# Attention of two layers: one head per row tile and per bank, 64-row tiles for the product with the values, and a two-tensor variance add

**Profile.** The page is one execution under the profiler, slowest core; times in us unless marked ns, Lnnn a source line. Parts: engine busy times, 40 slices in busy tenths (PEclk is TensorE's granted clock), DMA queues, the critical chain, the costliest instruction groups (busy, mean ns, idle before and its releaser), DMA issues. The chain is left out here.

```text
span 2106.0 us, 52874 instructions
## 1 busy us (share of the span) xinstructions
PE 2019.6 (96%) x18448; PEld 1865.0 (89%) x18448; DVE 1486.2 (71%) x3280; ACT 1019.4 (48%) x2122; POOL 609.1 (29%) x656
## 2 busy tenths in 40 slices
PE   7999999899999799999999999999999899999998
PEld 7988888799999699999999999999998788888886
DVE  7999989577777455555555555555555599999998
ACT  6777777455555322322223223222222476776675
POOL 4545555322222011011111111111111344444443
PEclk9999999899999899999999999999999899999999
DMA  3222222433223200111111001110110122112221
GB/s 107 77 68 76 64 74 76 132 101 92 82 85 91 67 24 17 32 31 31 31 31 31 26 19 31 31 31 31 31 31 21 27 63 61 53 53 61 61 61 46
DMA packets 149370, 113.31 MB, mean 54 GB/s; under 512 B 42944, under 2 KB 148800, under 8 KB 149312
## 3 DMA queue, kind: packets, MB, share of 16 engines
q1 hardware_dynamic: 149312, 112.52, 18.3%
HBM read 78.93 MB, written 33.55 MB: 53 GB/s over the span
## 5 line engine op out<-in xcount | busy, mean ns | idle before, releaser
L274 POOL TENSOR_TENSOR ln_rstd<-ln_var_eps,minus_half 128x2 f32<-128x2 f32 x128 | 90.8, 709 | 760.4 <-DVE ln_var_eps L267 759.3
L1723 ACT ACTIVATE l_cat_hi<-banks 128x512 fp32r<-128x512 f32 x128 | 76.5, 598 | 260.2 <-PE banks L1894 260.2
L182 PE MATMUL banks<-ln_hT_hi,square_w_hi_held 128*128 128x256 f32 x512 | 153.2, 299 | 5.1 <-DVE square_w_lo_held L657 3.2
L291 ACT ACTIVATE ln_h<-ln_x,ln_shift,ln_rstd 128x256 f32<-128x256 f32 x256 | 139.1, 591 | 31.5 <-DVE ln_shift L281 26.8
L182 PE MATMUL banks<-ln_hT_hi,l_g_w_hi 128*128 128x256 f32 x512 | 148.8, 291 | 4.1 <-PEq L1992 4.1
L182 PE MATMUL banks<-l_cat_hi,l_aw_hi 128*128 128x256 f32 x512 | 144.5, 282 | 0.0
L183 PE MATMUL banks<-ln_hT_lo,square_w_hi_held 128*128 128x256 f32 x512 | 144.3, 282 | 0.0
L184 PE MATMUL banks<-ln_hT_hi,square_w_lo_held 128*128 128x256 f32 x512 | 144.0, 281 | 0.0
L184 PE MATMUL banks<-ln_hT_hi,l_g_w_lo 128*128 128x256 f32 x512 | 142.6, 278 | 0.0
L183 PE MATMUL banks<-ln_hT_lo,l_g_w_hi 128*128 128x256 f32 x512 | 142.5, 278 | 0.0
L183 PE MATMUL banks<-l_cat_lo,l_aw_hi 128*128 128x256 f32 x512 | 141.6, 277 | 0.0
(11 more groups left out here) (244 smaller groups left out, 6994.1 us busy)
## 6 DMA issues: line engine op xcount, KB each, us to landing
hidden<-y SPq DMA_DIRECT2D x96, 256.0 KB, 2.1
ln_x<-hidden SPq DMA_DIRECT2D x96, 256.0 KB, 2.7
x_res<-hidden SPq DMA_DIRECT2D x96, 256.0 KB, 2.9
ln_x<-x SPq DMA_DIRECT2D x32, 256.0 KB, 2.8
x_res<-x SPq DMA_DIRECT2D x32, 256.0 KB, 3.0
out<-y SPq DMA_DIRECT2D x32, 256.0 KB, 2.1
l_adj_u<-adj SPq DMA_DIRECT2D x96, 16.0 KB, 2.3
l_stage_attnT<-L_attnT SPq DMA_DIRECT2D x4, 256.0 KB, 3.2
```

Of the source, the lines that this page charges most:

```text
L182: nc.tensor.matmul(out, lhs(lh), rhs(rh), start=start, stop=False, skip_group_check=True)
L274: self.nc.gpsimd.tensor_tensor(self.rstd[:, g.slot], self.var_eps[:, g.slot], self.core.minus_half[:, 0:PAIRS], ALU.pow).then_inc(self.rst ...
L291: last = self.nc.scalar.activation(self.h[:, u, p, :], self.x[:, u, p, :], ACT.Relu, bias=self.shift[:, u, p:p + 1], scale=self.rstd[:, u, ...
L1723: nc.scalar.activation(cat_hi[:, h * KC:(h + 1) * KC], halves(B_HP[h]), ACT.Relu).then_inc(cat_hi_ready.sem, 1)
```

**Starting point.**

- median of 3 runs: 2108.97 us (2105.99 to 2110.63)
- the profiled execution: 2107.84 us, span 2106.0 us
- TensorE busy: 2019.6 us (96%)
- VectorE busy: 1486.2 us (71%)
- ScalarE busy: 1019.4 us (48%)
- GpSimd busy: 609.1 us (29%)
- layer 0, 30 to 370 us: TensorE / VectorE / ScalarE / GpSimd: 327.74 / 308.50 / 254.20 / 182.78 us
- layer 1, 400 to 655 us: the same: 255.00 / 190.47 / 137.16 / 62.06 us
- layers 2 and 3, 660 to 1980 us: the same: 1277.26 / 841.91 / 516.50 / 287.95 us

**Task.**

```python
def attention(h, mask, heads):           # layer 0: 8 heads of 32; layer 1: 4 heads of 64
    q, k, v = h @ Wq (+ bq), h @ Wk (+ bk), h @ Wv (+ bv)        # biases in layer 0
    scores = einsum('bhsd,bhtd->bhst', q, k) / sqrt(HD)
    attn = softmax(where(mask, scores, very_negative))           # mask is 64 x 64 of each sequence
    out = einsum('bhst,bhtd->bhsd', attn, v)                     # layer 0: mask = 6 fixed ones, adj | I twice
    return out @ Wo + bo                                         # layer 1: mask = adj for all heads
h = maximum((x - mean(x)) / sqrt(var(x) + 1e-5), 0)
x = x + attention(h, ...)                # layers 2 and 3 are other graph layers of the same size
```

**Patch.** In layers 0 and 1 the keys are copied as they are (`k`, layer 0 by VectorE alone, layer 1 by ScalarE alone), and each head's score product becomes a matmul of its own on its own 32 (layer 0) or 64 rows, into the PSUM bank of its row tile. The value product becomes one matmul per head and sequence on 64 rows, with 32 (layer 0) or 64 output columns of the array. Layer 0 keeps its scores in four half-filled banks, which puts the keys into the bank of the transposed input and the output projection into one of the score banks, with new waits for both. The variance add takes a second tensor and a second operation (a maximum that changes nothing).

```diff
-        nc.vector.tensor_scalar(self.var_eps[:, u], self.mean_var[:, u, :, 1], LN_EPS, None,
-                                ALU.add).then_inc(self.var_eps_ready.sem, 1)
+        var = self.mean_var[:, u, :, 1]
+        nc.vector.scalar_tensor_tensor(out=self.var_eps[:, u], in0=var, scalar=LN_EPS, in1=var, op0=ALU.add,
+                                       op1=ALU.max).then_inc(self.var_eps_ready.sem, 1)
...
-    HH = heads // 2
-    TP = BANK // (heads * S)
-    NT = PAIRS // TP
+    NT = HPC // 2
+    ROWS_OF_TILE = PAIRS * KC * 2
+    BLOCKS = PAIRS * 2
...
-        k_bd = sb("k_bd", [P, 2, KC, NB, HPC, S], F32, MOVED)
-        v_bd = sb("v_bd", [P, 2, PAIRS, 2, HH, 2, VW], F32, HELD if direct else MOVED)
-        shifted = sb("shifted", [P, 2, NT, TP * heads, S])
-        prob = sb("prob", [P, 2, NT, TP * heads, S])
-        smax = sb("smax", [P, 2, NT, TP * heads])
-        probT = sb("probT", [P, 2, NT, TP * HH, P], F32, MOVED if direct else HELD)
-        rz = sb("rz", [P, 2, NT, TP * heads])
+        k = sb("k", [P, 2, KC, TOK], F32, MOVED)
+        v = sb("v", [P, 2, PAIRS, 2, HPC, VW], F32, HELD if direct else MOVED)
+        shifted = sb("shifted", [P, 2, NT, ROWS_OF_TILE, S])
+        prob = sb("prob", [P, 2, NT, ROWS_OF_TILE, S])
+        smax = sb("smax", [P, 2, NT, ROWS_OF_TILE])
+        probT = sb("probT", [P, 2, NT, BLOCKS, P], F32, MOVED if direct else HELD)
+        rz = sb("rz", [P, 2, NT, ROWS_OF_TILE])
         if direct:
...
         B_OT = 6 if direct else 0
-        B_Q, B_K, B_V, B_PROJ = 1, 2, 1, 3
-        B_S, B_O = 4, 6
-        B_PT = [4, 5] if NT == 2 else [5]
+        B_Q, B_K, B_V, B_PROJ = 1, 0 if direct else 2, 1, 3
+        B_S, B_O = 2 if direct else 4, 6
+        B_PT = [4, 5] if direct else [5]
+        W = ROWS_OF_TILE // 2 * S
         w_loaded = core.once("setup_loaded_" + tag)
         hi_split = core.once("setup_hi_" + tag)
         lo_split = core.once("setup_lo_" + tag)
         made = core.once("setup_made_" + tag)
-        MADE = 2 if direct else 4
+
+        def of_tile(t):
+            return ps[:, B_S + 2 * t:B_S + 2 * t + 2, 0:W].rearrange("q a (j t) -> q a j t", t=S)
+
+        def heads_of_v(b, c):
+            return ps[b * S:(b + 1) * S, B_V, :].rearrange("q (p n) -> q p n", p=PAIRS)[
+                :, :, c * P:(c + 1) * P].rearrange("q p (h e) -> q p h e", e=HD)
...
-            nc.gpsimd.memset(k_bd[:], 0.0).then_inc(made.sem, 1)
             if first:
                 pool.wait_ge(core.minus_half_ready.sem, 1)
                 ln.root(pool, g0)
-            nc.gpsimd.memset(v_bd[:], 0.0).then_inc(made.sem, 1)
-            pool.wait_ge(made.sem, 2)
             if not direct:
-                nc.gpsimd.memset(v_bd[0:S, :, :, :, :, 0, HD:VW], 1.0).then_inc(made.sem, 1)
-                nc.gpsimd.memset(v_bd[S:P, :, :, :, :, 1, HD:VW], 1.0).then_inc(made.sem, 1)
-                pool.wait_ge(made.sem, MADE)
+                nc.gpsimd.memset(v[:, :, :, :, :, HD:VW], 1.0).then_inc(made.sem, 1)
...
                 def evacuate_v():
                     after(act, v_in_psum, b1)
                     after(act, oT_in_psum if direct else o_in_psum, b1.back(2))
-                    for par in range(2):
-                        src = ps[0:S, B_V, :].rearrange("q (p j a e) -> q p j a e", p=PAIRS, j=HH, a=2)[:, :, :, par, :]
-                        last = nc.scalar.activation(v_bd[par * S:(par + 1) * S, b1.slot, :, 0, :, par, 0:HD], src, ACT.Copy)
+                    for c in range(KC):
+                        last = nc.scalar.activation(v[c * S:(c + 1) * S, b1.slot, :, 0, :, 0:HD], heads_of_v(0, c), ACT.Copy)
                     last.then_inc(v_act_ready.sem, 1)
...
-                    for hp in range(HPC // 2):
-                        r0 = hp * HD
-                        for c in range(KC):
-                            src = ps[r0:r0 + HD, B_K, c * TOK:(c + 1) * TOK].rearrange("p (b t) -> p b t", b=NB)
-                            dst = k_bd[r0:r0 + HD, b1.slot, c, :, hp, :]
-                            if bk is not None:
-                                last = nc.scalar.activation(dst, src, ACT.Identity, bias=b_col[r0:r0 + HD, 1, c:c + 1],
-                                                            scale=1.0)
-                            else:
-                                last = nc.scalar.activation(dst, src, ACT.Copy)
-                    last.then_inc(k_bd_act_ready.sem, 1)
+                    nc.scalar.activation(k[:, b1.slot], ps[:, B_K, :].rearrange("p (c t) -> p c t", c=KC),
+                                         ACT.Copy).then_inc(k_ready.sem, 1)
...
+                    if b1.exists(groups):
+                        after(dve, k_in_psum, b1)
+
+                        after(dve, scores_in_psum, b1.back(2))
+                        for c in range(KC):
+                            last = nc.vector.tensor_scalar(k[:, b1.slot, c], ps[:, B_K, c * TOK:(c + 1) * TOK],
+                                                           b_col[:, 1, c:c + 1], None, ALU.add)
+                        last.then_inc(k_ready.sem, 1)
                 else:
...
-                    after(dve, k_in_psum, b1)
-
-                    after(dve, scores_in_psum, b1.back(2))
-                    for hp in range(HPC // 2, HPC):
-                        r0 = hp * HD
-                        src = ps[r0:r0 + HD, B_K, :].rearrange("p (c b t) -> p c b t", c=KC, b=NB)
-                        dst = k_bd[r0:r0 + HD, b1.slot, :, :, hp, :]
-                        for c in range(KC):
-                            if bk is not None:
-                                last = nc.vector.tensor_scalar(dst[:, c], src[:, c], b_col[r0:r0 + HD, 1, c:c + 1], None, ALU.add)
-                            else:
-                                last = nc.vector.tensor_copy(dst[:, c], src[:, c])
-                    last.then_inc(k_bd_dve_ready.sem, 1)
                     after(dve, v_in_psum, b1)
                     after(dve, oT_in_psum if direct else o_in_psum, b1.back(2))
-                    for par in range(2):
-                        src = ps[S:P, B_V, :].rearrange("q (p j a e) -> q p j a e", p=PAIRS, j=HH, a=2)[:, :, :, par, :]
-                        last = nc.vector.tensor_copy(v_bd[par * S:(par + 1) * S, b1.slot, :, 1, :, par, 0:HD], src)
+                    for c in range(KC):
+                        last = nc.vector.tensor_copy(v[c * S:(c + 1) * S, b1.slot, :, 1, :, 0:HD], heads_of_v(1, c))
                     last.then_inc(v_dve_ready.sem, 1)
...
+                def mask_bank(hp):
+
+                    u, bank = c2.slot, B_S + hp
+                    rows_of_mask = mask[:, u].unsqueeze(2).to_broadcast([P, PAIRS, KC, S])
+                    for r in halves_of_rows:
+                        out = ps[r, bank, 0:W]
+                        if static_mask is None:
+                            nc.tensor.matmul(out, ident_bf[:, r], rows_of_mask, start=True, stop=False, skip_group_check=True)
+                            continue
+                        fixed = static_mask[:].rearrange("q (h t) -> q h t", t=S)
+                        both = hp + HPC < fixed.shape[1]
+                        if both:
+                            nc.tensor.matmul(out, ident_bf[:, r],
+                                             fixed[:, hp::HPC].unsqueeze(1).to_broadcast([P, PAIRS, KC, S]),
+                                             start=True, stop=False, skip_group_check=True)
+                        else:
+                            of_chunk = out.rearrange("q (p c t) -> q p c t", p=PAIRS, c=KC)
+                            nc.tensor.matmul(of_chunk[:, :, 0], ident_bf[:, r],
+                                             fixed[:, hp].unsqueeze(1).to_broadcast([P, PAIRS, S]),
+                                             start=True, stop=False, skip_group_check=True)
+                            nc.tensor.matmul(of_chunk[:, :, 1], ident_bf[:, r], mask[:, u],
+                                             start=False, stop=False, skip_group_check=True)
+
                 if c2.exists(groups):
                     u = c2.slot
-                    for t in range(NT):
-
-                        if t == 0:
-                            after(pe, mask_ready, c2)
-                            after(pe, q_ready, c2)
-                            after(pe, k_bd_act_ready, c2)
-                            after(pe, k_bd_dve_ready, c2)
-                        if NT == 2:
-                            after(pe, probT_ready, c2.back(1), t + 1)
-                        else:
-                            after(pe, shifted_ready, c2.back(1))
-                        if static_mask is not None:
-                            w0 = static_mask.shape[1]
-                            for r in halves_of_rows:
-                                nc.tensor.matmul(ps[r, B_S + t, 0:w0], ident_bf[:, r], static_mask[:],
-                                                 start=True, stop=False, skip_group_check=True)
```

(158 more changed lines are left out.)

**Effect.** The edit hardly moved the run time (-0.16%).

The changed kernel takes 2106.12 us (median, 2100.84 to 2111.78), the kernel before 2109.43 us (2105.84 to 2113.55) on the same chips: ratio 0.9984, 95% interval 0.9976 to 0.9992. It is faster, but by 3.3 us (0.16%) where I forecast 54, and outside my range.

The account below looks back on a forecast made before the run. It took layer 0 as bound by TensorE plus waits for scaled weights behind VectorE's chain, layer 1 by TensorE alone. Gains 26 + 19 + 20 less about 11 us made some 54 us: 2055 us, range 2012 to 2100.

Parts of the forecast that it names:

- What bounds layer 0: Layer 0: TensorE fills the 11.5 us step except 0.86 us waits for scaled weights, behind VectorE's chain beginning with the variance add.
- the term for the copies: Layer 0: block-diagonal copies leave VectorE (1.8 us to about 0.9) and ScalarE (1.6 us); neither then bounds the step.
- the term of 26 us that rested on it: Layer 0: variance add falls to some 0.15 us, softmax starts 0.95 us earlier, most waiting goes; 0.8 us x 32.
- TensorE's short matmuls: Layers 0 and 1: short records at an estimated 18 ns; layer 0 saves 0.6 us a step, 19 us over 32 steps.
- I booked 20 us: Layer 1, filled by TensorE alone: products of 0.6 us each, 0.9 us less a step, about 20 us by 32 steps, discounted.
- the dropped zeroing: Layers' starts: no longer zeroing the big tiles gives a few us.
- Later layers: Layers after the changed ones: their adds cost 0.17 us already and gain nothing.
- The rival that I named: Layer 0: records at 30 ns or worse, output projection waits for first shift; loses 0.9 us a step, 2120 us; slower 0.10.

**Why the prediction was wrong.**

**The main cause of the small gain.** In layer 0 each step begins with VectorE's row maxima, and these wait for two things in both kernels. One is the next input load: statistics, variance add, softmax, output sum and store follow each other, the load stands behind the store in the sync engine's queue, and the next statistics wait for the load. The other is GpSimd's subtraction, because a variance add that is held by it ends only with it. In the kernel before it was this hold that set the step, brought about by a load that came just too late for the add to run ahead of the subtraction. The change put 0.86 us of key copies ahead of the output sum, which delays store and load, and the add became 0.8 us shorter on average only because the load was that late: from the start of the statistics to the end of the output sum a step took 7.52 us before and 7.60 us after. So the 0.8 us a step by which TensorE's two products became shorter bought nothing: the step went from 11.40 to 11.36 us, and the wait of the statistics for the load grew from 0.4 to 1.36 us a step. With the store issued one step later, so that the load no longer queues behind a store that waits for its output sum, the load came early and the add ahead of the subtraction; the changed kernel then took 2060.4 us and the kernel before 2085.0 us: the change is worth 24.5 us there and 3 us here.

**What bounds layer 0: right for the kernel before, but the load and the place of the copies were left out.** I wrote that TensorE fills the step except for its waits for the scaled weights, and that a VectorE chain which begins with the held variance add stands ahead of those waits. For the kernel before the runs bear this out: with the variance read by an instruction that is not held, and nothing else changed, the step fell from 11.40 to 10.55 us, TensorE's waits for the scaled weights (11.2 us in 150) went, it was busy 149.5 of 150 us, and the kernel took 2089.6 us, 20.9 us less, where I had booked 26 us for this and the lighter copies together. What failed is the term for the copies. I counted them as load on VectorE and not by their place. In the kernel before they stood behind the output sum, 1.8 us a step that ran while the load was in flight, so that the statistics waited only 5.5 us in 14 waits for it; that short wait I did not follow. Of the copies 0.86 us a step are left, and the change moved them ahead of the output sum, where they delay the store and with it the load.

**The variance add would fall from 1.1 to about 0.15 us by its new form: wrong step, and the term of 26 us that rested on it.** The reading that GpSimd's subtraction holds it was right. The new form does not free it: in the kernel before, with the new form alone, it took 1061 ns and the kernel 2111.3 us, against 2109.0 us. The 291 ns in the changed kernel come from the load, which was so late that the add met only the end of the subtraction. The Trainium skill states in "SBUF — State Buffer", section "Who interferes with whom", that a VectorE instruction with two SBUF inputs contends with a GpSimd instruction that reads SBUF. The run agrees, with 1061 ns. The same section says that a reduction on this chip never contends; the run with the variance read through a one-element maximum (which leaves out the 1e-5) agrees, with 155 ns while GpSimd subtracts.

**Keys, load and hold trade against each other.** With the keys alone put back behind the output sum the changed kernel took 2100.6 us: the load came 0.7 us earlier and the hold took all of it, 998 ns instead of 291. The step stayed at 11.33 us. With the hold taken away as well it took 2082.0 us and the step 10.52 us. This is why the earlier load does not show alone: a held add ends with GpSimd's subtraction, and the row maxima begin when the later of the two, load with statistics or subtraction, is over. That the load alone would keep the changed kernel at 11.36 us is not shown, as the hold was not taken out there with the keys in their new place; at 291 ns against 155 ns unheld it had some 0.14 us a step left to give.

**TensorE's short matmuls: the step held, its size in layer 0 was larger, in layer 1 much smaller.** I estimated 18 ns between records (an fp32 matmul of these products shows as two) and 0.6 us less a step in layer 0; by my own rows, 3.31 us in sum against twice 1.2 us, it should have been 0.9 us less, and at 30 ns 0.5 us more, not 0.9. The records start about 11 and 13 ns apart. From the value product's start to the first query matmul two neighbouring steps took 3.27 and 3.56 us before, 2.39 and 2.87 us after, 0.79 us less on average. With the store one step later in both kernels, TensorE is nearly full in both, and the steps of 9.89 and 10.53 us differ by 0.64 us: there the gain is paid out. In layer 1, where TensorE was busy all of 150 us before, I booked 20 us and the trace shows 7.2 us (281.9 to 274.7 us between the same stores): the stretch went from 2.19 to 1.96 us. Both products take 0.70 us instead of 1.1, but a gap of 0.19 to 0.30 us follows one of them in each step looked at, which the profile puts down to issue, and the mask matmuls stand 0.34 us ahead of the scores where it was 0.21. What the gaps are was not tried.

**The rest.** The turn to layer 1 gave 3.6 us, of the size I had booked for the dropped zeroing (how much of it is the zeroing was not tried). Later layers: their adds did not change, as said. The rival that I named, records no faster than 30 ns, did not happen; the new wait of the output projection for the first shift did (6.4 us in 13 steps). It is nearly gone (0.3 us) where the keys stand behind the output sum and the variance is not held; what it costs by itself was not tried.

**What to carry to other kernels.**

Before booking a gain on the busiest engine, follow the ring once around the step, through the DMA queue's order: a load that is issued behind a store inherits everything that the store waits for. A wait of 0.3 us for it is worth a look even where another wait seems to set the step: here it decided whether the variance add came ahead of GpSimd's subtraction or under it. Give each copy its place and not only its length: here the copies between the output sum and the next statistics ran while the load was in flight, and the same work ahead of the output sum delayed the load. A small VectorE instruction that takes the time of the GpSimd instruction beside it is held, and its cure is another moment or an instruction that is seen not to be held (here the one-element reduction, not the two-tensor form).

**What the runs showed of the hardware.**

- Short matmuls on separate tiles start closer than the 18 ns that I had estimated. In layer 0's scores 64 records on eight tiles of 32 x 64 took 0.91 us with the last one about 0.22 us long, so (0.91 - 0.22) / 63 = 11 ns apart, at a granted clock of 1.00; the value product's 64 on tiles of 64 x 32 are 13.3 ns apart, where 32 on tiles of 128 x 64 had been 30 ns apart. The Trainium skill gives each matmul some 60 cycles of overhead ("TensorEngine Tiling (Array Packing)", section "Instruction Overhead"), which is 25 ns at 2.4 GHz as an estimate. Counted by record, the trace shows about half of it between starts, and there the measurement decides; counted by the program's matmuls, of two records each, it shows 22 and 27 ns, about the same.
- A hold by GpSimd depends on the order to a few tenths of a microsecond: the same one-tensor add took 1102 ns on average where it came just behind the start of the subtraction (209.85 and 209.76 us in one step), and 170 ns where it came ahead of it. With an instruction in its place that is not held, layer 0's step in the kernel before was 10.55 us instead of 11.40.
- In the kernel before the load was issued 0.43 us after the store in two of the unrolled steps at the start (49.09 and 49.52 us in one) and 0.65 and 1.02 us after it in the loop (205.17 and 205.82, 216.35 and 217.37). The steps up to the fifth store (80.49 us) took 10.3 to 10.7 us, with the add at 170 ns and ahead of the subtraction. That the later issue of the load is what lets the add fall under the subtraction was not tried.
